# The small tables' ids put on all partitions, look-ups moved between the moment steps, and tile 0's 18 gathers issued without a pause

**Trace summary.** How to read it: one execution, slowest core, us unless ns; L and a number is a source line. 1 busy time by engine, 2 the same in 40 slices (tenths; PEclk the granted TensorE clock), 3 DMA queues, 4 the chain that set the end, 5 groups by cost and what they waited for, 6 DMA issues and landing times.

```text
span 200.6 us, 3318 instructions
## 1 busy us (share of the span) xinstructions
PE 175.5 (87%) x1261; PEld 156.3 (78%) x1261; DVE 119.9 (60%) x390; ACT 73.2 (36%) x188; POOL 70.3 (35%) x79
## 2 busy tenths in 40 slices
PE   6999999790079989994999999679999989997995
PEld 5334999670079968993999899579989979987994
DVE  6445819979997875995042999903289990421000
ACT  2000576283304560435064313515431452642013
POOL 5343535755554555555555455550000000000000
PEclk9999999999559999998599999969999999997999
DMA  5993000000000000000000000000000000000000
GB/s 179 409 370 104 10 13 11 7 10 11 10 11 10 10 11 11 8 10 10 13 10 10 13 11 9 10 10 3 3 0 0 0 3 0 5 0 0 0 3 0
DMA packets 4354, 6.63 MB, mean 33 GB/s; under 512 B 1737, under 2 KB 3401, under 8 KB 4210
## 3 DMA queue, kind: packets, MB, share of 16 engines
q1 hardware_dynamic: 1410, 3.63, 5.2%
q0 software_dynamic: 2304, 1.18, 4.0%
q10 hardware_dynamic: 624, 1.60, 2.1%
HBM read 6.41 MB, written 0.00 MB: 32 GB/s over the span
## 4 chain that ended last, share of the span: by engine, by line
PE 65%; DVE 28%; issue 4%; ACT 3%; DVEq 0%
PE bank L330 19%; PE bank L331 9%; PE bank L263 7%; PE bank L336 5%; PE bank L295 5%; DVE folded L657 5%; PE bank L277 4%; DVE prod L785 4%; DVE prod L770 3%; PE bank L340 3%; DVE picked L593 3%; DVE prod L608 3%; DVE rows L598 2%; PE bank L343 2%; PE bank L372 2%
## 5 line engine op out<-in xcount | busy, mean ns | idle before, releaser
L248 POOL DMA_INDIRECT rows<-in_tbl_dram,idx x72 | 69.5, 965 | 63.8 <-DMA rows<-in_tbl_dram,idx 47.6
L330 PE MATMUL bank<-diag,prod 128*128 128x108 f32 x256 | 55.4, 316 | 15.7 <-DVE prod L785 13.3
L330 PEld LDWEIGHTS bank<-diag,prod 128*128 128x128 f32 x256 | 43.4, 213 | 16.7 <-issue 16.7
L646 DVE COPY t<-bank 13x128 f32<-13x128 f32 (+1 forms) x64 | 16.8, 263 | 39.3 <-PE bank L331 38.6
L331 PE MATMUL bank<-diag,prod 128*77 128x64 f32 x256 | 39.6, 239 | 0.0
L331 PEld LDWEIGHTS bank<-diag,prod 128*77 128x77 f32 x256 | 34.4, 163 | 0.0
L475 ACT COPY t<-bank 55x256 f32<-55x256 f32 (+2 forms) x48 | 14.1, 294 | 38.4 <-PE bank L331 38.1
L491 ACT ACTIVATE diag<-prod,quad 128x416 f32<-128x416 f32 (+1 forms) x32 | 17.0, 605 | 28.9 <-DVE prod L608 28.9
L277 PE MATMUL bank<-small,onehot 128*128 128x256 f32 (+1 forms) x64 | 17.9, 410 | 1.2 <-ACT v L453 0.8
L593 DVE TENSOR_TENSOR picked<-bank,chosen 128x320 f32<-128x320 f32 (+2 forms) x24 | 13.1, 547 | 5.3 <-PE bank L277 3.4
L336 PEld LDWEIGHTS bank<-t,v 128*128 128x128 f32 x104 | 13.8, 214 | 2.4 <-ACT t L483 2.0
(11 more groups left out here) (73 smaller groups left out, 207.5 us busy)
## 6 DMA issues: line engine op xcount, KB each, us to landing
rows<-in_tbl_dram,idx POOLq DMA_INDIRECT x72, 2.4
small<-in_small_dram SPq DMA_DIRECT2D x1, 1120.0 KB, 10.4
wt<-in_W_top_dram SPq DMA_DIRECT2D x2, 512.0 KB, 13.4
w2t<-in_w2t_dram ACTq DMA_DIRECT2D x1, 832.0 KB, 6.5
w2t<-in_w2t_dram SPq DMA_DIRECT2D x1, 832.0 KB, 7.8
w1t<-in_w1t_dram ACTq DMA_DIRECT2D x1, 640.0 KB, 12.7
w1p<-in_w1p_dram SPq DMA_DIRECT2D x1, 521.0 KB, 5.1
idx<-in_ids_dram ACTq DMA_DIRECT2D x1, 39.0 KB, 8.8
```

The lines of the kernel that those rows point to most:

```text
L248: pool.indirect_dma_start(rows[t][:, f, :], None, tables[f], bass.IndirectOffsetOnAxis(ap=idx[:, t, f:f + 1], axis=0)).then_inc(s_got[t][p ...
L330: nc.tensor.matmul(m0[:, g % GBANK, :, 0:JW], prod[:, G, 0:P], diag[:, G, :, :], start=True, stop=True)
```

**Starting point.**

| what | value |
|---|---|
| time, median of 3 runs | 200.53 us (198.76 to 203.16) |
| profiled execution, its own time | 202.43 us |
| span of its trace | 200.6 us |
| TensorE (PE) busy | 175.5 us, 87% |
| VectorE (DVE) busy | 119.9 us, 60% |
| ScalarE (ACT) busy | 73.2 us, 36% |
| chain of waits, by engine | PE 65%, DVE 28%, issue 4%, ACT 3% |
| moments (L330 and L331) in the chain | 28% of the span |
| tile 0's 18 gathers on GpSimd | issued from 2.97 to 40.1 us, in bursts of 3; 1.25 us from one to the next within a burst |
| granted TensorE clock, mean | 0.94 |

**Computes.**

```python
e = stack([tbl_0[ids[:, 0]], ..., tbl_25[ids[:, 25]]], axis=1)        # (512, 26, 32) float32
x1 = einsum('bik,bjk,hij->bhk', e,  e, W1) + b1                       # W1 (128, 26, 26)
x2 = einsum('bik,bjk,hij->bhk', x1, e, W2) + b2                       # W2 (128, 128, 26)
z = concatenate([x1, x2], axis=1).sum(-1)                             # (512, 256)
h = concatenate([z, dense_ctx], axis=1)                               # (512, 272)
h = maximum(h @ W_top1 + b_top1, 0); h = maximum(h @ W_top2 + b_top2, 0)
y = h @ W_top3
```

**Patch.**

- `idt` is laid out by tile and loaded with a stride of 0 onto all 128 partitions (`idb`, 512 KB per tile). `one_hot(t)` makes the one-hot matrix of one tile on VectorE; TensorE's broadcast is gone.
- Tile 0's look-ups go between the fold steps; VectorE picks and runs `half_a(0)` ahead of the symmetric terms.
- The look-ups of the next tile go behind each moment step and inside `z2_low`, all through bank 7, and VectorE picks between the evictions. A step writes all its first matmuls (`m0`) before its second ones (`m1`), with a semaphore each. ScalarE evicts `m0` first.
- Step 0 of the next tile no longer waits for `y`; `spread` of part 1 starts ahead of `relu2`; the 12 filler matmuls ahead of the last tile are gone, 16 stand ahead of tile 0's transposes, and 16 instead of 6 at the start.
- GpSimd issues tile 0's 18 gathers without waiting for each burst of 3.

```diff
-WARM = 6
-FILL = 12
+WARM = 16
+FILL = 16
...
+BEHIND = {6: 0, 8: 1, FOLDS - 1: 2, FOLDS: 3, FOLDS + 1: 4, FOLDS + 2: 5}
...
                     for f in range(g0, f1):
-                        if f > g0 and (f - g0) % BURST == 0:
+                        if t and f > g0 and (f - g0) % BURST == 0:
                             pool.wait_ge(s_got[t][part], 16 * (f - g0))
                         pool.indirect_dma_start(
                             rows[t][:, f, :], None, tables[f],
                             bass.IndirectOffsetOnAxis(ap=idx[:, t, f:f + 1], axis=0)).then_inc(s_got[t][part], 16)
-                    pool.wait_ge(s_got[t][part], 16 * (f1 - g0))
+                    if t:
+                        pool.wait_ge(s_got[t][part], 16 * (f1 - g0))
...
-            broadcast()
...
+            def look_up(t, pick):
...
+                if pick == 0:
+                    pe.wait_ge(s_oh, t + 1)
+                if t == 0:
+                    if pick == 0:
+                        pe.wait_ge(s_small, 16)
...
+                else:
+                    pe.wait_ge(s_pick, t * len(PICKS) + pick)
...
+            def step(t, s):
+
+                b0 = 3 * (s % 2)
+                if s == 0:
+                    pe.wait_ge(s_pa, t + 1)
+                    pe.wait_ge(s_diag, (t + 1) * LATE_PART)
+                    pe.wait_ge(s_late, t + 1)
+                if s == 1:
+                    if t:
+                        pe.wait_ge(s_y, t)
+                    else:
+                        pe.wait_ge(s_sf, DONE["v1"])
+                if s >= 2:
+                    pe.wait_ge(s_e0, t * STEPS + s - 1)
+                for g in range(GSTEP):
+                    G = s * GSTEP + g
+                    if G % GPROD == 0:
+                        pe.wait_ge(s_pb, t * PRODS + G // GPROD + 1)
+                    m0 = bank[b0 + g // GBANK][:].rearrange("p (g r j) -> p g r j", g=GBANK, r=QUADS)
+                    mm = nc.tensor.matmul(m0[:, g % GBANK, :, 0:JW], prod[:, G, 0:P], diag[:, G, :, :], start=True, stop=True)
+                mm.then_inc(s_m0, 1)
+                if s >= 2:
+                    pe.wait_ge(s_e1, t * STEPS + s - 1)
+                    pe.wait_ge(s_eg, t * STEPS + s - 1)
+                for g in range(GSTEP):
+                    G = s * GSTEP + g
+                    m1 = bank[b0 + 2][0:M1, :].rearrange("p (g r j) -> p g r j", g=GSTEP, r=QUADS)
+                    mm = nc.tensor.matmul(m1[:, g], prod[:, G, P:P + M1], diag[:, G, :, JLOW:], start=True, stop=True)
+                mm.then_inc(s_m1, 1)
...
             for q in range(DONE["ctB"]):
                 make(q)
-            pe.wait_ge(s_oh, len(SMALL))
-            pe.wait_ge(s_small, 16)
-            look_up(0, (0, 1))
+                if q in BEHIND:
+                    look_up(0, BEHIND[q])
+            pe.wait_ge(s_sf, FREE[DONE["ctB"]])
+            for _ in range(FILL):
+                nc.tensor.matmul(bank[0][:, 0:P], ident[:], ident[:], start=True, stop=True)
             for q in range(DONE["ctB"], DONE["v1"]):
                 make(q)
-            look_up(0, (2, 3, 4, 5))
-            pe.wait_ge(s_sf, DONE["v1"])
+            pe.wait_ge(s_sf, HIGH)
             pe.wait_ge(s_pad, 1)
             for t in range(TILES):
-                if t:
-                    pe.wait_ge(s_y, t)
-                if t == TILES - 1:
-                    keep_clock(t)
-                moments(t)
-                if t < TILES - 1:
-                    pe.wait_ge(s_e0, t * STEPS + 3)
-                    pe.wait_ge(s_eg, t * STEPS + 3)
-                    look_up(t + 1, (0, 1))
-                pe.wait_ge(s_e0, t * STEPS + STEPS)
-                pe.wait_ge(s_eg, t * STEPS + STEPS)
+                more = t < TILES - 1
+                for s in range(STEPS):
+                    step(t, s)
+                    if more:
+                        if s == 0 and t == 0:
+                            pe.wait_ge(s_sf, DONE["v1"])
+                        look_up(t + 1, s)
                 if t == 0:
+                    pe.wait_ge(s_e0, STEPS - 1)
+                    pe.wait_ge(s_e1, STEPS - 1)
+                    pe.wait_ge(s_eg, STEPS - 1)
                     for q in range(DONE["v1"], len(SETUP)):
                         make(q)
                     pe.wait_ge(s_sf, len(SETUP))
                     pe.wait_ge(s_vec, 32)
                     pe.wait_ge(s_wt, 48)
-                if t < TILES - 1:
-                    look_up(t + 1, (2, 3, 4))
-                z2_low()
-                if t < TILES - 1:
-                    look_up(t + 1, (5,))
-                z2_high()
+                pe.wait_ge(s_e0, (t + 1) * STEPS)
+                z2_low(0, 6)
+                if more:
+                    look_up(t + 1, 4)
+                z2_low(6, HALF)
+                if more:
+                    look_up(t + 1, 5)
+                z2_high(t)
                 if t == 0:
                     pe.wait_ge(s_z1w, 1)
+                pe.wait_ge(s_eg, (t + 1) * STEPS)
...
+            act.dma_start(idb[:, 0, :], on_all(io["idt"], 0, 1)).then_inc(s_idb[0], 16)
...
+            act.dma_start(idb[:, 1:TILES, :].rearrange("p t n -> p (t n)"),
+                          on_all(io["idt"], 1, TILES - 1)).then_inc(s_idb[1], 16)
...
+            def one_hot(t):
+
+                if t < 2:
+                    dve.wait_ge(s_idb[t], 16)
+                link(nc.vector.tensor_scalar(idb[:, t, :], idb[:, t, :], CROWS - 1, None, ALU.bitwise_and))
+                linked()
+                nc.vector.tensor_scalar(onehot[:, t % 2, :], idb[:, t, :], placef_of[:, 0:1], None,
+                                        ALU.is_equal).then_inc(s_oh, 1)
...
+            for i in range(len(PICKS)):
+                pick(0, i)
+            half_a(0)
...
-            pick(0)
-            half_a(0)
             half_b(0)
             dve.wait_ge(s_sf, DONE["ctB"])
             cross = cross_b(folded, ct[1])
-            add(cross, 0, False)
-            bands(0, 0, 2)
-            add(cross, 1, True)
-            bands(0, 2, STEPS)
-            for t in range(1, TILES):
-                pick(t)
-                half_a(t)
-                half_b(t)
-                bands(t)
+            for t in range(TILES):
+                more = t < TILES - 1
+                if more:
+                    one_hot(t + 1)
+                for s in range(STEPS):
+                    bands(t, s)
+                    if more:
+                        pick(t + 1, s)
+                    if t == 0 and s < 2:
+                        add(cross, s, s == 1)
+                if more:
+                    for i in range(STEPS, len(PICKS)):
+                        pick(t + 1, i)
+                    half_a(t + 1)
+                    half_b(t + 1)
...
+def on_all(ids, t, n):
+
+    return bass.AP(tensor=ids.tensor, offset=ids.offset + t * len(SMALL) * P, ap=[[0, P], [1, n * len(SMALL) * P]])
```

More of the change, by code:

```diff
@@ L110 @@
 DONE = {kind: q + 1 for q, (kind, first, n) in enumerate(SETUP)}
+FOLDS = DONE["fold"]
+HIGH = DONE["ctB"] + 4
+HOME = [RING[q % len(RING)] for q in range(DONE["ctB"])] + [0, 1, 2, 0] + [3, 4, 5, 7] + [0, 1, 2, 0]
+FREE = [max([p + 1 for p in range(q) if HOME[p] == HOME[q]], default=0) for q in range(len(SETUP))]
+BEHIND = {6: 0, 8: 1, FOLDS - 1: 2, FOLDS: 3, FOLDS + 1: 4, FOLDS + 2: 5}
 def dlrm_tower(nc, io, tables, out):
@@ L141, in dlrm_tower @@
         idx = sb("idx", [P, TILES, FIELDS], I32)
-        idt = sb("idt", [len(SMALL), BATCH], I32)
-        place = sb("place", [len(SMALL), BATCH], I32)
-        placef = sb("placef", [len(SMALL), BATCH])
+        idb = sb("idb", [P, TILES, len(SMALL) * P], I32)
         place_of = sb("place_of", [P, 1], I32)
         placef_of = sb("placef_of", [P, 1])
-        onehot = sb("onehot", [P, len(SMALL), BATCH])
+        onehot = sb("onehot", [P, 2, len(SMALL) * P])
+        chunk_no = sb("chunk_no", [P, MAXC], I32)
+        chunkf = sb("chunkf", [P, MAXC])
         small = sb("small", [P, SPLACE[-1]])
@@ L159, in dlrm_tower @@
         h1 = sb("h1", [P, MT1, P])
+        ones = h1[:, 0, :]
         h2 = sb("h2", [P, MT2, P])
@@ L163, in dlrm_tower, with arrive @@
         bank = [ctx.enter_context(nc.psum_tensor(f"bank{i}", [P, 512], F32)) for i in range(8)]
[L164 to L170, removed]
+        Z1, Z2 = bank[2], bank[1]
+        L1 = [bank[3], bank[4], bank[5], bank[0]]
+        L2, L3 = bank[1:3], bank[3]
         factor = bank[6][:, 0:GROUPS * HALF].rearrange("p (g f) -> p g f", f=HALF)
         def home(q):
-            return LATE[q - DONE["v1"]] if q >= DONE["v1"] else bank[RING[q % len(RING)]]
+            return bank[HOME[q]]
+        def arrive(t, pick):
+            return bank[6 + pick % 2] if t == 0 else bank[7]
         s_idx = [sem(f"s_idx{i}") for i in range(2)]
         s_got = [[sem(f"s_got{t}_{part}") for part in range(3)] for t in range(TILES)]
```

(145 more changed lines are left out.)

21 lines of the change are left out of this document (5 added, 16 removed).

**Predicted.** Two chains bound the kernel: VectorE's work ahead of tile 0's moments, and per tile the moments, then VectorE's picks and products beside TensorE's contractions and dense layers. 200.5 - 10 - 7 - 3 = 180.5 us; predicted 181 us, 173 to 190.

**After the run.** Faster: a run takes 11.1% less time than it did.

| | before | after |
|---|---|---|
| time, median | 200.47 us (198.76 to 203.16, 4 runs) | 177.62 us (177.10 to 178.21, 4 runs) |
| ratio to before | | 0.8887, 95% interval 0.8814 to 0.8959 |
| profiled execution, span of its trace | 202.43 us, 200.6 us | 177.10 us, 175.4 us |
| start of the moments of tiles 0, 1, 2, 3 | 56.46, 94.51, 131.49, 167.92 us | 49.83, 84.92, 115.75, 146.59 us |
| from there to the next start, or to the end | 38.1, 37.0, 36.4, 32.7 us | 35.1, 30.8, 30.8, 28.8 us |

Of the 25.2 us between the two spans, 6.6 lie ahead of tile 0's moments, 3.0 at the change from tile 0 to 1, 6.1 and 5.6 at the next two, and 3.9 in the last tile. So three quarters of the gain lie behind the head. The spans differ by more than the medians (22.9 us), because the profiled execution of the kernel before took 202.43 us, 2 us more than its median.

What follows compares the result with a forecast made beforehand.

Steps and rivals of the forecast that it cites:

- the head: Ahead of tile 0's moments: broadcast goes, folds start near 10 us instead of 19, moments start at 46.5 us; minus 10 us.
- the three tile changes: From one tile's moments to the next: net minus 2 to 3 us per change, three times, minus 7 us.
- the last tile: Last tile: the fill (2.94 us) goes and z2_low starts about 1 us earlier and runs shorter; minus 3 us.
- moving four of six look-ups and picks under the moments: Per tile: removes about 5 us from VectorE's chain behind the moments; TensorE's tail is about 16 us.
- a TensorE without an idle stretch before step 0 keeps its clock: Per tile, in the moments: TensorE no longer idles before step 0, keeps the clock, and the 32 groups take about 12.4 us.
- 12.4 for the groups: Per tile's moments: the 32 groups take about 12.4 us, the stretch between the fill and the last eviction.
- 3 for the look-ups: Between the moment steps of a tile: look-ups cost 3 us, set against the gain.
- 2 of waiting for one_hot: First look-up of a tile: one_hot runs behind eight products, needs 2.3 us, holds TensorE about 2 us; may cost clock.
- TensorE's tail end together with the first products: Behind a tile's moments: TensorE's own tail of about 16 us ends together with VectorE's first products.
- they no longer hold `half_b`: Head: tile 0's gathers, issued by 25 us at 1.25 us each instead of by 40, no longer hold half_b.
- an earlier and shorter `z2_low`: Last tile: z2_low, 4.80 us before, starts about 1 us earlier and comes nearer the 2.9 us of other tiles.

**Why the time fell by 23 us.**

The time fell from 200.47 to 177.62 us; the forecast was 181 us, 173 to 190. The total was near, but its terms were not: the head was put at 10 us and gave 6.6, the three tile changes were put at 7 us and gave 14.7, the last tile was put at 3 us and gave 3.9. These are read from the two traces and add up to 25.2 us, as the traced execution of the kernel before was 2 us above its median. The errors of the head and of the tile changes partly cancelled, which was luck, and the reason given for the tile changes was wrong.

**The main cause: ScalarE's part-1 spreads moved ahead of `relu2`.** In the kernel before, TensorE ended layer 3, ScalarE copied `y`, and only then made the last four pieces of the next tile's `diag`, 1.95 us. TensorE stood idle for 2.35 us, and tile 2's moments began at a granted clock of 0.72 over their first 6 us. With the spreads made while TensorE runs layer 2, step 0 follows layer 3 by 0.12 us at clock 1.00. Put back behind `y` alone, the time rose to 189.53 us, by 11.9 us. Moved forward in the kernel before, with its filler taken out and nothing else, the time fell to 189.81 us, a ratio of 0.9537 (0.9417 to 0.9656), and the period from one tile's moments to the next from 37.0 to 32.0 us. From both sides it is about half of the gain.

**The look-ups between the steps.** The prediction said that moving four of six look-ups and picks under the moments shortens VectorE's chain by 5 us, and that this lets step 0 start sooner. That step failed. VectorE's first products were ready at about 127.4 us, and step 0 started at 131.49 us; VectorE was not what it waited for. The profile's inferred releaser, VectorE's `prod`, misled. With all look-ups and picks behind the moments again the kernel took 180.30 us: their place is worth 2.7 us. TensorE's work is the same in either order, and only some waits for banks go. The stretch behind the moments did shrink by the 5 us that were forecast, from 21.5 to 16.8 us, but by other means: about 2.5 us of it is work of TensorE, nearly all look-ups that moved from this stretch into the moments, and 2.2 us is idle time of TensorE, nearly all of it the closed gap.

**The clock.** That a TensorE without an idle stretch before step 0 keeps its clock was right: it was 1.00 in all moments after. The price of the old gap is its idle time and the clock behind it. Tiles 1 and 2 each had a gap of 2.35 us; their moments then took 15.5 us at 0.79 and 14.1 us at 0.88, and in the same order of matmuls at 1.00, in the kernel before with the spreads early, they took 12.4 us. So the clock cost 3.1 us once and 1.7 us once, on top of the gap. The Trainium skill, "TensorE: Matmul & The Clock Gate", section "HAM oscillation — how this bites in real kernels", describes such a loop, in which the wait in each round makes the next busy stretch start at half rate. The trace with the spreads put back shows the same course: a gap of 2.25 us, then a granted clock of 0.55 over 7.1 us, at the change from tile 1 to 2. The waits in the page's loop are longer than this gap, so that a gap this short is enough is shown by the traces here.

**The moments with look-ups between them.** This is where the forecast's size was off. Its terms give 17.4 us for them: 12.4 for the groups, 3 for the look-ups and 2 of waiting for one_hot. Tile 1's took 14.0 us. The wait for one_hot did not come, the look-ups added 2.1 us (11.9 us with the look-ups behind), and the new order of matmuls saved about 0.6.

**one_hot.** It was put at 2.3 us on VectorE and expected to hold TensorE for about 2 us at each first look-up. Its two passes over 1024 elements took 0.68 and 0.75 us, and at tile 1 TensorE ran from step 0 into the look-ups with no wait. The estimate had scaled a pass over 512 elements that took 0.59 us, and came out 0.9 us too long. That is not why the wait is missing, though: VectorE begins the eight products at 82.15 us and ends them at 85.7, while step 0 starts only at 84.92 and lasts until 88.0, so that even passes of 2.3 us would have ended with it. The forecast had TensorE's tail end together with the first products; VectorE was 2.8 us ahead. The Trainium skill, "VectorE: DVE Perf Modes", section "What auto-detection actually checks", says that an operation with one source takes a faster mode when source and destination lie in SBUF and their outermost dimensions are both even or equal. The traces agree for the comparison that makes the one-hot matrix: 0.75 us for 1024 elements from SBUF, and also 0.75 us for 512 elements in the kernel before, which read them from PSUM. The pass of 0.59 us also went from SBUF to SBUF and does not fit; why it took so long stays open.

**The head.** The forecast had the moments at 46.5 us; they start at 49.83. The folds start at 11.45 us, not at 10, released by the weights' load, and their first 28 passes run partly at a low clock. VectorE's terms then ran nearly without a pause as forecast, its first products were ready at about 47.1 us, but TensorE had idled 7.8 us, its transposes ran at a granted clock of 0.57, and ScalarE's evictions and spreads followed them. With the filler lengthened to bridge the idle time, the moments came 1.2 us sooner after the first transpose, but at 49.79 us all the same, and the time was 177.12 us; the spread held the rest. Of the 6.6 us, holding the folds back to 18.45 us with more warm-up matmuls gave back 5.05 (182.61 us): that much is the broadcast. The rest, 1.6 us, is at most the new order on VectorE. The 6.6 us belong to one execution of the kernel before, whose broadcast took 14.02 us. An execution of that kernel with early spreads, which change nothing ahead of the moments, had a broadcast of 10.64 us and its moments at 52.65 us. So the head's share of the gain depends on the execution taken, and 6.6 us is probably above the typical one.

**The gathers.** The forecast said they no longer hold `half_b`. They had not held it in the kernel before either: all had landed by 41.7 us, and VectorE transposed their rows at 52.84 us. In the changed kernel with the pauses back, the last landed by 42.9 us, ahead of the 43.8 us at which VectorE wants them, and the time was 178.58 us (177.05 to 178.62) against 177.62 us (177.10 to 178.21), no difference that these runs resolve.

**The last tile.** The forecast made up its 3 us from the filler that goes and from an earlier and shorter `z2_low`. The filler, 2.94 us, stood ahead of tile 3's moments, so in the traces it belongs to the third tile change: with the filler counted as the forecast did, the three changes gave about 11.8 us and the last tile about 6.8. The part on `z2_low` was right in kind and too small: it takes 3.10 us instead of 4.80 and starts directly behind the last moment step, where TensorE had idled 1.8 us for the evictions.

**What stays open.** The 12.4 us that the forecast gave the 32 groups is what the old order takes at full clock; the changed kernel needs less. In a step, all first matmuls now stand ahead of all second ones. Tile 3's moments take 11.84 us in the changed kernel, and 12.44 us were needed at full clock in the old order; about 0.6 us per tile, read from the traces and not undone by itself. Taking the filler out was not undone by itself either, and why a gap of 2.35 us cost 3.1 us of clock at one tile and 1.7 us at the next is not shown.

**What to carry to other kernels.**

Where an engine waits for several things, list when each was finished before believing the releaser that the profile names: here a 2 us piece of work on a third engine stood behind a result that nobody needed yet, and moving it was worth half of a gain of 23 us. An idle time of 2.35 us of TensorE between two busy stretches cost 1.7 to 3.1 us on top of itself here, so such a gap is worth closing even where the work on both sides is fixed. Moving work between two stretches of the same busy engine brought only the waits that it removed, 2.7 us here.

**What the hardware showed that was not expected.**

- The gap that lowered the clock was short: 2.25 to 2.35 us of idle time behind a tail with a pause of 0.23 us. In the kernel before with the early spreads, step 0 came 0.34 us behind layer 3, and the clock stayed at 1.00.
- The same 28 fold passes took 4.34, 6.04, 6.26, 7.34 and 7.52 us in five of these kernels, the shortest behind 17 us of warm-up matmuls. The old broadcast took 14.02 us in the kernel before and 10.64 us in the same kernel with early spreads, which change nothing ahead of it. A difference of 3.4 us is most of the 4.4 us over which the runs of the kernel before spread; that it is the cause of that spread is not shown.
- The 128-partition id load (512 KB) ahead of the weights let the folds start at 11.45 us; the first id load of the gathers released GpSimd at 4.9 us instead of 3.0.
